# Class token as one column in a vision tower layer, with its output product moved from the first step to the last

**Profile.** How to read it: one execution, slowest core, us unless ns; L and a number is a source line. 1 busy time by engine, 2 the same in 40 slices (tenths; PEclk the granted TensorE clock), 3 DMA queues, 4 the chain that set the end, 5 groups by cost and what they waited for, 6 DMA issues and landing times.

```text
span 549.7 us, 11921 instructions
## 1 busy us (share of the span) xinstructions
PE 494.8 (90%) x4664; PEld 455.4 (83%) x4664; DVE 429.7 (78%) x520; ACT 203.4 (37%) x261; POOL 251.0 (46%) x172
## 2 busy tenths in 40 slices
PE   0805997959999999999999999999999999999976
PEld 0302556859999999999999999999999999999965
DVE  5999899977878786867787777778787878786771
ACT  1111444534251625334343525352525244343410
POOL 5838663675171726353443627170716253541301
PEclk9965898979999999999999999999999999999978
DMA  7924200210103031212121220203030212121211
GB/s 295 400 108 154 95 1 10 49 39 11 33 27 78 14 74 35 63 38 48 38 48 38 48 56 30 57 29 76 10 76 21 67 46 48 38 39 39 39 39 39
DMA packets 51670, 34.29 MB, mean 62 GB/s; under 512 B 37536, under 2 KB 46240, under 8 KB 51392
## 3 DMA queue, kind: packets, MB, share of 16 engines
q1 hardware_dynamic: 51648, 33.99, 22.4%
HBM read 21.00 MB, written 12.98 MB: 62 GB/s over the span
## 4 chain that ended last, share of the span: by engine, by line
PE 76%; DVE 6%; ACT 1%; issue 0%; DVEq 0%
PE F L805 35%; PE Q L805 24%; PE T L863 5%; PE T L823 5%; PE HT L832 3%; DVE fl L1061 2%; PE F L875 2%; PE F L886 1%; PE T L888 1%; DVE E L1052 1%; DVE ot L1024 1%; DVE qk L994 1%; DVE ET L1014 0%; DVE mx L1007 0%; DVE E L1008 0%
## 5 line engine op out<-in xcount | busy, mean ns | idle before, releaser
L805 PE MATMUL F<-fh,hh 128*128 128x256 f32 x544 | 112.1, 288 | 1.1 <-ACT hh L763 1.1
L805 PE MATMUL F<-fl,hh 128*128 128x256 f32 x544 | 108.9, 282 | 0.0
L662 POOL TENSOR_TENSOR QA<-qkc,cst 128x1024 f32<-128x1024 f32 x17 | 41.7, 2455 | 128.9 <-DMA qkc<-qk_scratch 128.9
L805 PE MATMUL Q<-wh,hh 128*128 128x256 f32 x408 | 94.3, 298 | 0.0
L805 PE MATMUL Q<-wl,hh 128*128 128x256 f32 x408 | 87.8, 282 | 0.0
L805 PEld LDWEIGHTS F<-fh,hh 128*128 128x128 f32 x544 | 84.4, 192 | 3.4 <-ACT hh L763 1.5
L805 PEld LDWEIGHTS F<-fl,hh 128*128 128x128 f32 x544 | 84.4, 192 | 0.0
L805 PE MATMUL F<-fh,hl 128*128 128x256 f32 x544 | 71.4, 284 | 0.0
L763 ACT ACTIVATE hh<-hw 128x512 fp32r<-128x512 f32 x34 | 21.5, 633 | 132.6 <-DVE hw L1033 131.1
L805 PEld LDWEIGHTS Q<-wh,hh 128*128 128x128 f32 x408 | 67.9, 191 | 1.6 <-DVE wl L1067 0.3
L805 PEld LDWEIGHTS Q<-wl,hh 128*128 128x128 f32 x408 | 68.1, 191 | 0.5
(11 more groups left out here) (142 smaller groups left out, 846.8 us busy)
## 6 DMA issues: line engine op xcount, KB each, us to landing
out_rows<-E SPq DMA_DIRECT2D x64, 128.0 KB
qk_scratch<-qk SPq DMA_DIRECT2D x17, 256.0 KB, 3.2
qkc<-qk_scratch SPq DMA_DIRECT2D x17, 256.0 KB, 2.7
stage<-in_wt SPq DMA_DIRECT2D x2, 2048.0 KB, 13.8
ring<-in_wq SPq DMA_DIRECT2D x8, 512.0 KB, 8.3
wsum<-in_wkv SPq DMA_DIRECT2D x1, 2048.0 KB, 21.2
xc<-in_x SPq DMA_DIRECT2D x32, 64.0 KB, 2.4
lora_a<-in_fa SPq DMA_DIRECT2D x1, 1024.0 KB, 5.0
```

The costliest lines, as they stand in the source:

```text
L662: g.tensor_tensor(QA[:, :, :, :], qkc[:, 0, :, :].unsqueeze(2).to_broadcast([P, B, R, D]), mask_q.unsqueeze(1).unsqueeze(3).to_broadcast([ ...
L805: m = mm(dst[:, at:at + 256], t[:, k, :], a[:, k, cols.start + at:cols.start + at + 256], start=(n == 0 and at == 0), stop=(n == 3 * K - 1 ...
```

**Old kernel.**

- median of 3 runs: 550.25 us (550.17 to 550.44)
- the profiled execution: its time, its span: 551.5 us, 549.7 us
- busy: TensorE, VectorE, ScalarE, GpSimd: 494.8, 429.7, 203.4, 251.0 us
- chain that ended last: TensorE, VectorE: 76%, 6% of the span
- mean granted TensorE clock: 0.957

**Reference program.**

```python
h = tok_ref(A_abslog, A_phase, x, 1024)                     # (32, 64, 1024)
h = concatenate([broadcast_to(cls_tok, (32, 1, 1024)), h], axis=1)
h = h + attn_ref(layernorm(h), Wq, bq, Wk, bk, Wv, bv)
h = h + ffn_ref(layernorm(h), W, bias, A, Bf, coeffs, scales)

def attn_ref(x, ...):      # q: 32 heads, k and v: 8 heads, of 32
    scores = einsum('bsdh,bseh->bsde', q, k) / sqrt(D)
    return einsum('bsde,bseh->bsdh', softmax(scores), v).reshape(...)

def ffn_ref(x, ...):       # one linear map with a gated low-rank update
    return einsum('bsd,od->bso', x, W) + bias + update
```

**Change tried.** The class token's group is no longer a full 128-token tile in `hw`, `hh`, `hl`. Its column (128 partitions by 8) is split into `c1h`, `c1l` for the projections and, after attention, `c2h`, `c2l` for the output; a broadcast of one column stands in as the stationary operand, so the matmuls are as many and as large as before. Its rows by token come from matmuls with the identity into `cls_htok`. Step 1 no longer has an output product. The class token's output product now runs in the last attention step, in two halves into the two banks of `Q`, around the last group's attention; its rows are stored by one transfer from `pm`. In the start part of VectorE, two of the splits of the output weights (`output_lo`) come later, and the powers of group 2 come ahead of the attention of group 0.

```diff
-F1_FIRST, F1_SECOND, V_FIRST = 2, 16, 14
+F1_FIRST, F1_SECOND, V_FIRST, CLS_SPLIT = 2, 16, 14, 12
...
@@ sync
                 def store(n):
-                    wait("y_ready", n + 1)
+                    wait("y_ready", n)
...
+                def store_cls():
+                    wait("cls_rows", 2)
+                    sp.dma_start(out[:, 0, :], cls_y[0:C, :]).then_inc(s["cls_out"], 16)
...
@@ scalar
                 def start():
-                    h_transposed(0, 0)
-
                     a_.activation(fh[:, K - 1, :], stage[:, K - 1, :], ACT.Copy).then_inc(s["last_hi"], 1)
-                    h_by_token(0, 0)
+                    h_by_token(0, cls_htok)
                     h_transposed(1, 1)
-                    h_by_token(1, 1)
+                    h_by_token(1, htok[1])
                     keys(0)
                     values(0)
                     exponential(0)
-                    attended_hi(0, 0)
                     keys(1)
                     values(1)
...
@@ tensor
+                def of_token(col, k):
+                    return col[:, k:k + 1].to_broadcast([P, P])
...
+                def cls_by_token():
+                    for k in range(K):
+                        m = mm(HT[:, P * k:P * k + P], of_token(clst, k), ident, start=True, stop=True)
+                    m.then_inc(s["trans_done"], 1)
...
+                def cls_projected():
+                    pe.wait_ge(s["cls_split"], 2)
+                    pe.wait_ge(s["queries_split"], 1)
+                    run(queries_keys((c1h, c1l, of_token))).then_inc(s["qk_done"], 1)
+                    run(value_passes((c1h, c1l, of_token))).then_inc(s["v_done"], 1)
...
+                def cls_output(half_):
+
+                    at = slice(512 * half_, 512 * half_ + 512)
+                    return passes(Q[:, at], (c2h, c2l, of_token), fh, fl, at)
...
                 def start():
-                    h_by_token(0, 0)
-                    pe.wait_ge(s["queries_split"], 1)
-                    queries_keys_hi(0, 0)
-                    queries_keys_lo(0, 0)
-                    values_first(0, 0)
-                    values_second(0)
+                    cls_by_token()
+                    cls_projected()
                     h_transposed(1, scored=False)
                     h_by_token(1, 1)
                     queries_keys_hi(1, 1)
...
+                def first_step():
+
+                    pe.wait_ge(s["otok_read"], 1)
+                    h_transposed(2, scored=True)
+                    h_by_token(2, 0)
+                    queries_keys_hi(2, 0)
+                    scores(1)
+                    queries_keys_lo(2, 0)
+                    values_first(2, 0)
+                    attention(1)
+                    attention_turned(1)
+                    values_second(0)
                     pe.wait_ge(s["output_split"], K - F_LO_POOL)
                     pe.wait_ge(s["output_split_pool"], 1)
 
                 def step(i, u):
 
+                    if not later(i, 2):
+                        first_step()
+                        return
...
+                    if attend and not load:
+                        pe.wait_ge(s["cls_ready"], 1)
+                        pe.wait_ge(s["qk_evac"], i + 1)
+                        pe.wait_ge(s["vt_ready"], i + 1)
+                        run(cls_output(0)).then_inc(s["cls_product"], 1)
                     if attend:
                         attention(i)
                     if load:
                         values_first(i + 1, 1 - u)
+                    if attend and not load:
+                        run(cls_output(1)[:CLS_SPLIT])
                     if attend:
                         attention_turned(i)
                     if load:
                         values_second(1 - u)
+                    if attend and not load:
+                        run(cls_output(1)[CLS_SPLIT:]).then_inc(s["cls_product"], 1)
...
@@ vector
+                def added_by_token(n, tok):
+                    dve.wait_ge(s["otok_done"], n + 1)
+                    c = tok[:, :, :].rearrange("p (q m) a -> p q m a", q=2)
+                    signal(v.tensor_tensor(c, c, OTOK.rearrange("p (q a) -> p q a", q=2).unsqueeze(2).to_broadcast([P, 2, J, P]),
+                                           ALU.add), "otok_read", n + 1)
+
+                def cls_attended():
+
+                    dve.wait_ge(s["ott_done"], 1)
+                    signal(v.tensor_tensor(c2[:, :].rearrange("p (q m) -> p q m", q=2), clst[:, :].rearrange("p (q m) -> p q m", q=2),
+                                           OT[:, :, 0:1].to_broadcast([P, 2, J]), ALU.add), "cls_added", 1)
+                    link(v.tensor_copy(c2h[:, :], c2[:, :]))
+                    v.tensor_tensor(c2l[:, :], c2[:, :], c2h[:, :].bitcast(F32), ALU.subtract).then_inc(s["cls_ready"], 1)
+                    added_by_token(0, cls_htok)
...
+                def cls_rows():
+
+                    dve.wait_ge(s["h2b_ready"], 1)
+                    dve.wait_ge(s["tok_done"], LAST)
+                    for half_ in range(2):
+                        at = slice(512 * half_, 512 * half_ + 512)
+                        dve.wait_ge(s["cls_product"], half_ + 1)
+                        v.scalar_tensor_tensor(
+                            cls_y[:, at].rearrange("p (a k) -> p a k", k=K), Q[:, at].rearrange("p (a k) -> p a k", k=K), cls_rs2,
+                            cls_htok[:, :, 64 * half_:64 * half_ + 64].rearrange("p k a -> p a k"), ALU.mult, ALU.add).then_inc(s["cls_rows"], 1)
...
                     signal(v.tensor_tensor(wl[:, :, at], wsum[:, :, at], wh[:, :, at].bitcast(F32), ALU.subtract), "queries_split", 1)
-                    h_lo(0, 0)
-                    variance_first(0, 0)
+                    v.tensor_copy(c1h[:, :], clst[:, :]).then_inc(s["cls_split"], 1)
+                    dve.wait_ge(s["cls_split"], 1)
+                    v.tensor_tensor(c1l[:, :], clst[:, :], c1h[:, :].bitcast(F32), ALU.subtract).then_inc(s["cls_split"], 1)
+                    variance_first(0, cls_htok)
                     powers_first(1)
                     powers_second(1)
                     queries_keys(0)
                     output_lo(F_LO_POOL, F_LO_POOL + 1)
                     values(0)
-                    output_lo(F_LO_POOL + 1, K - 1)
+                    output_lo(F_LO_POOL + 1, F_LO_POOL + 2)
                     h_lo(1, 1)
-                    variance_first(1, 1)
-                    output_lo(K - 1, K)
+                    variance_first(1, htok[1])
+                    output_lo(F_LO_POOL + 2, F_LO_POOL + 3)
                     scores(0)
                     queries_keys(1)
                     weights(0)
-                    attention(0)
-                    attended(0, 0)
                     powers_first(2)
                     powers_second(2)
+                    attention(0)
                     values(1)
-                    variance_second(0, 0)
+                    cls_attended()
+                    output_lo(F_LO_POOL + 3, K)
+                    variance_second(0, cls_htok, cls_var2)
+
+                def first_step():
+
+                    h_lo(2, 0)
+                    variance_first(2, htok[0])
+                    scores(1)
+                    weights(1)
+                    queries_keys(2)
+                    attention(1)
+                    attended(1, 1)
+                    powers_first(3)
+                    values(2)
+                    powers_second(3)
+                    variance_second(1, htok[1], var2)
```

More of the change, by code:

```diff
@@ L510, in tower @@
         qm = sb("qm", [P, R, 8, 16])
+        cls_y = pm[:, :, :, :].rearrange("p r k c -> p (r k c)")
         qt = pt[:, :, :, :].rearrange("p r k c -> p (r k c)")[:, 0:R * P].rearrange("p (r a b) -> p r a b", r=R, a=8)
@@ L522, in tower @@
         bn = sb("bn", [P, 2, 12])
-        var1, rs1, var2, rs2 = (stat[:, i + 4:i + 5] for i in range(4))
+        var1, rs1, var2, rs2, cls_var2, cls_rs2 = (stat[:, i + 4:i + 5] for i in range(6))
+        cls_htok = sb("cls_htok", [P, K, P])
+        c1h, c1l, c2h, c2l = (sb(n, [P, K], F32R) for n in ("c1h", "c1l", "c2h", "c2l"))
+        c2 = sb("c2", [P, K])
         mv1, mv2 = sb("mv1", [P, 2]), sb("mv2", [P, 2])
@@ L596, in store @@
                 def store(n):
-                    wait("y_ready", n + 1)
+                    wait("y_ready", n)
                     for r in range(R):
[L599 to L604, removed]
+                        sp.dma_start(out[:, bass.ds((n - 1) * R + (1 + r), 1), :].rearrange("c o n -> c (o n)"),
+                                     E[C * r:C * r + C, :]).then_inc(s["y_out"], 16)
+                def store_cls():
+                    wait("cls_rows", 2)
+                    sp.dma_start(out[:, 0, :], cls_y[0:C, :]).then_inc(s["cls_out"], 16)
                 def start():
@@ L615, in step @@
                         load_x(i + 2)
-                    store(i - 1)
+                    if not attend:
```

(143 more changed lines are left out.)

4 lines of the change are left out of this document (2 added, 2 removed).

**Predicted.** The prediction took TensorE to bound the steps, with waits only in the last step and at the start. It summed 550.25 + 4.6 (end) - 3.5 (start) = 551.4 us, range 548.8 to 554.0.

**Effect.** The kernel now needs 0.59% more time.

The kernel after the change takes 553.81 us (median of 4 runs, 553.30 to 553.98) against 550.35 us before, a ratio of 1.0059 (95% interval 1.0046 to 1.0071): 3.5 us slower. Run again on another occasion beside the kernel before, it gave a ratio of 1.0098 (1.0065 to 1.0132). The profiled execution has a span of 551.7 us and took 553.8 us; that of before took 551.5 us, 1.15 us above its own median, so the two traces understate the loss by about as much.

The account below looks back on a forecast made before the run.

Parts of the forecast that it names:

- 4.6 us lost at the end: Last step: 11.3 us of moved matmuls, less 4.0 us of waits and 2.7 us of clock, move the end out 4.6 us.
- 3.5 us returned at the start: First step: without the class token's product, the first real group's output product starts earlier, giving back some 3.5 us.
- 4.0 us of filled waits: Last step: the moved matmuls fill TensorE's three waits for the last group's softmax and sums, 4.0 us.
- 2.7 us of full clock given back: Closing product of 96 matmuls: TensorE keeps its clock up, so 14.01 us becomes 11.3 us, worth 2.7 us.
- the first of the three waits: Last step: TensorE's wait of 1.13 us, put down with 1.83 and 1.08 us to the last group's softmax and sums.
- The step that failed: Start: the early chain gains about 2 us because splits of output weights, such as those of 2.81 us, leave VectorE's chain.
- The stretch behind it: Start: 21 to 23 us of alternating work from the next state-space product until the first real group's output product.
- 145 to 147 us: Forecast start of the first real group's output product, instead of 149.31 us.
- The low clock: Start: gaps, with TensorE 2.21 us busy in 8 and mean granted clock 0.72, keep it slow for part of the stretch.
- a state-space product that must wait: Start: the next state-space product must wait for the class token's addition by token; no separate size given.

**Why the prediction was right in direction and too small in size.**

The prediction said 551.4 us, about 1 us slower: 4.6 us lost at the end, 3.5 us returned at the start. The measured loss is 3.5 us (553.81 against 550.35 us, ratio 1.0059, interval 1.0046 to 1.0071). The direction held because the end was sized nearly right; the return at the start, which was to cancel most of it, hardly came.

**The main cause.** The class token's output product, 11.2 us of matmuls, had stood in the first step, where it filled waits; taking it from there returned almost nothing, and in the last step it costs about 4 us. With the product left out of the changed kernel altogether, the time was 0.9990 of the kernel before (0.9968 to 1.0011): 0.6 us less, though the product is in neither place. With the class token kept as a column but its product in the first step in the order of before, the time was 0.9998 (0.9980 to 1.0016), so the column form is not the cause.

**The end: the mechanism was right, the sizes nearly.** The prediction took 11.3 us of matmuls against 4.0 us of filled waits and 2.7 us of full clock given back. The matmuls took 11.2 us and the waits went; the closing product fell from 14.01 to 10.90 us, 3.1 us. From group 15's output product to the end of the last it is 36.48 us after and 32.77 us before: 3.7 us, and 4.7 us against the kernel without the product. One reading was not right: the first of the three waits, 1.13 us, was put down to the last group's softmax and sums. Its releaser is VectorE's copy of group 15's output rows out of `F`, which the attention overwrites. The moved product filled this wait too.

**The start: the return of 3.5 us was mis-sized.** The runs show 0.6 us, at most 1.8 us; the first pair of traces 2.1 us. Of that pair, the execution of before took 551.5 us, 1.15 us above its median, so it may overstate the return; the prediction also took its starting point, the first real group's output product at 149.31 us, from that execution, and the time of the kernel before from the median.

- The step that failed: VectorE's chain at the start was to gain about 2 us from splits of the output weights that leave it. VectorE did take up the class token's scores 2.9 us earlier (109.46 us, 112.32 before), but the matmuls that turn the class token's attention started at 119.83 us instead of 120.16: 0.3 us. Timelines of VectorE and TensorE, before and then after:

```profile
112.32 1.22 DVE L1007 TENSOR_REDUCE mx<-T 128x32 f32<-128x1024 f32 x1
120.16 0.69 PE L886 MATMUL F<-cst,ot 128*128 128x128 f32 x2 [1.68 <-DVE ot L1024]
...
109.46 1.23 DVE L1051 TENSOR_REDUCE mx<-T 128x32 f32<-128x1024 f32 x1 [1.25 <-PE T L881]
119.83 0.69 PE L904 MATMUL F<-cst,ot 128*128 128x128 f32 x2 [4.61 <-DVE ot L1068]
```

  The powers of group 2, now ahead of the normalization of this attention, take 3.8 us of VectorE, 2.56 us of it in an operation that takes 1.23 us elsewhere, and TensorE waits 4.61 us. With the powers put back behind the normalization, the turning started 2.7 us earlier, but the state-space product of group 2 then waited 3.18 us for GpSimd's half of the powers; the kernel took 1.0040 of before (1.0010 to 1.0071), which is not clearly better than the change.
- The stretch behind it was sized about right: 21 to 23 us were estimated from the state-space product of group 2 to the first real output product, and it took 21.0 us in the first profiled execution (126.21 to 147.24) and 22.6 in the second (126.62 to 149.18). What came late was its start: 145 to 147 us less these 21 to 23 is about 124 us, and it started at 126.21. The low clock, which was named and had no price of its own, makes most of that spread. In the first execution the matmuls of the state-space product took 3.61 us where they take 1.73 at the full clock, then the clock was full; in the second the transposition and the first projections were slow as well. There the first real output product began 62.15 us behind the first operation after the setup and not 59.68, against 61.65 us before the change; 1.5 us of these 2.5 lie in that stretch. Behind that point the work is hardly idle, so this goes into the time.

**What was not the reason.** The prediction saw a state-space product that must wait for VectorE's addition of the class token's attention by token. It did, 2.86 us, but this wait alone was not the bound. With that addition ahead of VectorE's copy of group 1's values, the product ran early, but ScalarE's copy of it came about 2 us late (TensorE waited 3.10 us for it, 1.11 in the changed kernel), and the kernel took 1.0068 of before (1.0044 to 1.0092). With group 1's scores ahead of the state-space product, the latter waited 4.26 us for the shared banks, and the kernel took 1.0107, beside 1.0098 for the changed kernel. In these two runs, and in the one with the powers put back, taking away one wait brought up another. That the first step is held by several chains of nearly the same length, through the engines' queues and one set of banks, is the reading that fits; it is not shown beyond these three.

**What stays open.** The spans of the two traces differ by 2.0 us: 3.7 more at the end, 0.6 more in the steps between, 2.1 less at the start and 0.2 less behind the last matmul. The rest of the 3.5 is mostly the 1.15 us by which the profiled execution of before lay above its median; where in that execution they lie is not shown. The loss itself measured 0.59% once and 0.98% (0.65 to 1.32) the second time. A kernel without the product but with VectorE's order of before was not run, so how much of the lost return is due to the reordering is open, and so is which combination would return the 11 us.

**What to carry to other kernels.**

Before moving matmuls out of a stage, ask what they hide there: at the start of a pipeline, filler may be free, and taking it out returns only what the chain behind it lets through. The price at the other place is read well from waits and clock (here 11.2 us cost about 4); the return needs the whole chain of the emptied stage, queue by queue, with the lower clock for an engine that becomes idle. To settle such a change, leave the moved work out altogether: one run tells its price at the new place and its worth at the old.

**What the runs showed of the hardware.**

- VectorE's product of 1,024 columns (`pm`) that takes 1.23 us elsewhere took 2.56 us here. It started at 114.42 us, while GpSimd's splits of the output weights ran, and ended 1.07 us after them (1.08 us after them in the second profiled execution of the same kernel, where it took 2.41 us); the two timelines, VectorE and GpSimd:

```profile
114.42 2.56 DVE L995 TENSOR_TENSOR pm<-xc,u 128x1024 f32<-128x1024 f32 x1
...
108.60 7.31 POOL L692 TENSOR_TENSOR fl<-stage,fh 128x1024 fp32r<-128x1024 f32 x3
```

  VectorE seems to have waited for GpSimd and then to have run at its usual speed. With the powers put behind the normalization, the same operation started at 116.63 us, behind the end of the splits at 115.60 us, and took 1.23 us. In the Trainium skill, "SBUF — State Buffer", section "Who interferes with whom", a VectorE instruction with two SBUF inputs contends with a GpSimd instruction that reads SBUF, and the order of issue decides which of the two is blocked. The trace agrees: the product was issued during the last of GpSimd's three splits, which end at 115.91 us, and ended behind them.
- The same kernel kept the low clock for different lengths in two executions. TensorE waited 4.61 us up to 119.83 us in the first and 4.46 us up to 120.08 us in the second. The granted clock was 0.50 (1.2 GHz) from 117 to 121 us in the first and mixed up to 133; in the second it was 0.61 from 117 to 121 us, 0.50 in every window from 121 to 133 us and 0.76 from 133 to 137. The Trainium skill, "TensorE: Matmul & The Clock Gate", section "What's actually happening", says that the number of slow matmuls at the start of one and the same kernel varies from run to run. Here it is a stretch later in the kernel, and these two executions differ in the same way.
- A stationary operand broadcast from one column costs no more than a full tile: 48 of the class token's 96 output matmuls took 5.47 us, 0.114 us each, and the last group's 96 took 10.90 us, 0.114 us each.
